# Convolution of three chunks in each of the first five own heads, forms behind heads six and seven, sums behind the eighth

## The diff under test

The convolutions of the 16 chunks are laid out as three in each of the first five own heads and one in the sixth, where there were two in each of the eight. The third convolution of a head stands behind the head's scans on VectorE; its tap on ScalarE stands behind the squares of q. The SiLU bursts stand behind heads two, four and six instead of three, six and eight. The first set of forms stays behind the sixth head, the second and the third both stand behind the seventh, and the sums of the first weights stand right behind the scans of the eighth.

```diff
-CONV_AT = {h: range(2 * h, 2 * h + 2) for h in range(H1)}
-FORM_AT = {5: (0, (0, 0), (4, 1)), 6: (1, (0, 0), (0, 1)), 7: (2, (4, 0), (4, 1))}
-SILU_AT = {2: range(0, 5), 5: range(5, 11), 7: range(11, 16)}
+CONV_AT = {h: range(min(3 * h, NCH), min(3 * h + 3, NCH)) for h in range(H1)}
+FORM_AT = {5: [(0, (0, 0), (4, 1))], 6: [(1, (0, 0), (0, 1)), (2, (4, 0), (4, 1))]}
+SILU_AT = {1: range(0, 5), 3: range(5, 11), 5: range(11, 16)}
...
                     E.tensor_tensor_scan(z, gbc[:, h:h + 1].broadcast_to((128, SUB)), z,
                                          sc[:, SUB - 1:SUB] if s else carry[:, h:h + 1],
                                          ALU.mult, ALU.add).then_inc(S["mscan"], 1)
-                if h in FORM_AT:
-                    m, x, y = FORM_AT[h]
+                if len(CONV_AT[h]) == 3:
+                    conv(CONV_AT[h][2])
+                if h == H1 - 1:
+                    att_sums(0)
+                for m, x, y in FORM_AT.get(h, ()):
                     for p in range(4):
                         att_form(two(aforms[m][:, p * NTOK:(p + 1) * NTOK]), p, lnpair(x[0] + p, x[1]),
                                  lnpair(y[0] + p, y[1]), ALU.add)
-            att_sums(0)
             E.wait_ge(S["mq"], 2 * H1)
```

## The computation

```python
h = layernorm(x)
x_conv = silu(causal_conv4(h) + conv_b)          # per channel, 4 taps
q, k = l2norm(h @ Wq.T), l2norm(h @ Wk.T)        # per head, 16 heads of 128
v, gate = h @ Wv.T, sigmoid(x_conv @ gate_w.T + gate_b)
S[t] = gamma * S[t-1] + k[t] * v[t]              # scan over time
x = x + layernorm((gate * S * q) @ Wo.T)
h = layernorm(x)
x = x + fwht(silu(h @ W1.T) * (h @ W3.T)) @ W2.T
```

## Baseline

| | |
|---|---|
| Time, median of 3 | 2143.98 us (2143.45 to 2144.89) |
| The profiled execution's own time | 2147.29 us |
| Its span, slowest core | 2145.7 us (all cores: 2135.4 to 2145.7) |
| TensorE matmul busy | 2079.8 us, 97% of the span |
| VectorE busy | 1448.3 us, 67% |
| ScalarE busy | 696.7 us, 32% |
| Granted TensorE clock, mean per core | 0.994 to 0.996 |

### One profiled run, no edit

One profiled execution on the slowest core, in us unless ns is written; L12 is line 12 of the kernel. 1 busy time (PEld: TensorE's weight loads), 2 busy tenths in 40 slices (PEclk: granted clock), 3 DMA queues, 4 the chain that ended last, 5 costly groups with the idle time before them and its releaser, 6 DMA issues.

```text
span 2145.7 us, 29086 instructions; the slowest of 8 cores (2135.4 to 2145.7 us)
## 1 busy us (share of the span) xinstructions
PE 2079.8 (97%) x9422; PEld 939.9 (44%) x9614; DVE 1448.3 (67%) x2291; ACT 696.7 (32%) x1106; POOL 179.7 (8%) x344
## 2 busy tenths in 40 slices
PE   5999999989999999999999999999999999999999
PEld 2444444434444444444444444444444444444444
DVE  4768866786666127743888898888888885444442
ACT  3355346645555465421233332223333100000000
POOL 2000000000000100111000000000000000000000
PEclk9999999999999999999999999999999999999999
DMA  9844444434444974789854644444444756555552
GB/s 153 222 70 69 79 70 78 69 59 69 89 81 78 239 133 66 122 132 147 203 114 82 156 88 91 79 83 92 82 79 88 159 111 131 110 111 117 118 118 60
DMA packets 65731, 230.60 MB, mean 107 GB/s; under 512 B 6448, under 2 KB 6576, under 8 KB 64560
## 3 DMA queue, kind: packets, MB, share of 16 engines
q0 software_dynamic: 48960, 178.28, 48.6%
q1 hardware_dynamic: 16624, 50.44, 7.2%
HBM read 385.98 MB, written 20.97 MB: 190 GB/s over the span
## 4 chain that ended last, share of the span: by engine, by line
PE 81%; DVE 8%; issue 4%; DMA 3%; ACT 3%; DVEq 0%; POOL 0%; ACTq 0%; POOLq 0%
PE ps L774 29%; PE ps L379 26%; PE ps L787 18%; PE ps L560 5%; DMA xcv<-w 1%; PE ps L725 1%; DVE rc L866 1%; DMA wring<-w 1%; DMA att<-xdup 1%; DMA wring<-wv 1%; DVE att L893 0%; DVE att L869 0%; DVE rc L1254 0%; DVE xcv L869 0%; PE ps L421 0%
## 5 line engine op out<-in xcount | busy, mean ns | idle before, releaser
L379 PE MATMUL ps<-xcv,wring 128*128 128x512 bf16 x1127 | 252.5, 379 | 2.1 <-DVE xcv L869 0.7
L379 PE MATMUL ps<-att,wring 128*128 128x512 bf16 x1005 | 227.2, 379 | 1.1
L787 PE MATMUL ps<-x_sb,wring 128*128 128x512 bf16 x943 | 216.1, 379 | 0.9
L774 PE MATMUL ps<-xcv,wring 128*128 128x512 bf16 x848 | 203.3, 380 | 3.9 <-ACT sc L1693 3.0
L1736 POOL DMA_DIRECT2D wring<-w x208 | 109.7, 530 | 1144.8 <-PE ps L774 587.8
L774 PE MATMUL ps<-xcv,lnx 128*128 128x512 bf16 x846 | 203.4, 380 | 1.1 <-issue 0.2
L774 PE MATMUL ps<-lnx,wring 128*128 128x512 bf16 x847 | 202.6, 379 | 0.9
L379 PEld LDWEIGHTS ps<-xcv,wring 128*128 128x128 bf16 x1152 | 111.9, 98 | 136.4 <-issue 2.3
L379 PE MATMUL ps<-lnx,wring 128*128 128x512 bf16 x752 | 169.0, 379 | 0.5
L379 PEld LDWEIGHTS ps<-att,wring 128*128 128x128 bf16 x1024 | 100.1, 98 | 120.8
L1254 DVE TENSOR_TENSOR rc<-wring 128x512 bf16<-128x512 bf16 x60 | 25.5, 425 | 181.2 <-DMA wring<-w 180.1
(11 more groups left out here) (258 smaller groups left out, 2837.3 us busy)
## 6 DMA issues: line engine op xcount, KB each, us to landing
wring<-w POOLq DMA_DIRECT2D x208, 512.0 KB, 5.8
x_sb<-x SPq DMA_DIRECT2D x4, 4096.0 KB, 30.7
wring<-wk POOLq DMA_DIRECT2D x28, 512.0 KB, 5.9
wring<-wv POOLq DMA_DIRECT2D x28, 512.0 KB, 6.0
wring<-wq POOLq DMA_DIRECT2D x16, 512.0 KB, 5.8
wring<-wg POOLq DMA_DIRECT2D x16, 512.0 KB, 7.2
wring<-wo POOLq DMA_DIRECT2D x16, 512.0 KB, 11.8
res<-x_sb SPq DMA_DIRECT2D x8, 1024.0 KB, 30.0
```

What stands on the lines that cost most here:

```text
L379: mm = E.matmul(bank(bk), wv[:, c * 128:(c + 1) * 128], rhs(c), start=(c == 0), stop=(c == NCH - 1), skip_group_check=True)
L774: mm = E.matmul(bank(QB[v][out[m]]), lhs[m][:, c * 128:(c + 1) * 128], RHS[m][:, c * SUB:(c + 1) * SUB], start=(n < 4 and c == 0), stop=(c ...
L787: return E.matmul(bank(2 * (d % 2) + s), wbuf(L2[4 * d + u])[:, g * 512 + i * 128: g * 512 + (i + 1) * 128], half(hid_dn(c), s), start=fir ...
```

## On the chip

Change in run time: -0.30%.

The changed kernel takes 0.9970 of the time before (95% interval 0.9959 to 0.9981), 6.4 us of 2144. The profiled one took 2138.66 us with a span of 2137.1 us on the slowest core.

What follows compares the result with a forecast made beforehand. The prediction took TensorE to bound the stretch from 279 to 449 us, with a wait of 8.49 us for VectorE behind it; 11 us gained less 3.8 us of new stalls gave 7 us, so 2137 us, range 2132.5 to 2141.5.

Steps and rivals of the forecast that it cites:

- the eight subtractions: VectorE's subtractions ahead of the third product of the pairs: should still be in time for it; no size given.
- two stalls behind the SiLU bursts: Behind heads two and four, a third tap of 1.13 us ahead of the bursts: about 0.5 and 3.3 us new stalls.
- The sum of the stalls: New TensorE stalls behind heads two and four, subtracted from the 11 us gain as 3.8 us.
- the hand-off: From the last own head to the pairs' first products: nearly all of 8.49 us and 2.5 us slow matmuls saved, 11 us.
- its way to the slow side: TensorE stalls 3 to 4 us in each of five heads and its clock falls too, about 2150 us; slower 0.05.
- The other side: VectorE falls behind in every three-convolution head, taps hold the norms, TensorE stalls 3 to 4 us each: about 2150 us; slower 0.05.

## Afterwards

### Why the prediction was right, and where it was short

The forecast was a gain of 7 us, to 2137 us; the comparison shows 6.4 us (4.1 to 8.8 by its interval), and the median is 2138.66.

**The main cause.** Before the change VectorE worked almost without a break (one wait of 0.74 us) through the last of the eight heads, two convolutions of 4.0 us included, and then a form of 2.47 us, so that the sums which the first product of the pairs needs came 8.49 us after TensorE had finished its last q group; behind this wait the clock stood at its lower level for a while. With the convolutions in the first heads that wait is gone. From the start of the last two q groups to the third product it took 22.25 us before (441.75 to 464.00 on core 2) and 11.30 us after (448.58 to 459.88 on core 3): 10.95 us, where the forecast had 11, of them 8.5 for the wait and an estimated 2.5 for the clock. The start of the third product in the kernel before, on core 2:

```profile
464.00 1.89 PE L560 MATMUL ps<-lnx,wring 128*128 128x512 bf16 x8
```

The forecast that the eight subtractions would be in time for the third product held but for a wait of 0.35 us, which is in the 11.30. With the convolutions and bursts alone moved, the wait was 1.85 us; with forms and sums alone moved it was 8.48 us, and the time 2147.39 beside 2147.7. So the convolutions are the condition, and the order of forms and sums removes the rest, 2.41 us of the way to the third product (184.92 us with the convolutions and bursts alone, 182.51 with both).

**The cost in the early heads.** The forecast expected two stalls behind the SiLU bursts, about 0.5 us behind head two and 3.3 behind head four, because the tap of a third convolution stands ahead of the burst and waits for a VectorE that is late from the first burst. Measured were 0.24 and 3.42 us, the second made of 2.03 us of waiting for VectorE, 1.15 us of tap and the 0.24 us that such a burst cost before. Without the first burst the second found VectorE in step, and the stall was 1.27 us with the burst itself unchanged.

**The term that was missing.** The sum of the stalls had no price for the clock behind the new one. The 16 matmuls after it took 5.30 us instead of 3.62, at a mean granted clock of 0.68, so 1.68 us more were lost on most cores. With it the sum is 10.95 for the hand-off, less 3.42 and 1.68, while the wait of 0.24 us behind head two takes the place of the one of the same size in the kernel before: 5.85 us, against 5.67 measured from the first own matmul to the third product on core 3. The forecast named this fall of the clock only in its way to the slow side.

**What did not come.** The other side, about 2150 us, wanted a stall of 3 to 4 us in each of the five heads with three convolutions. VectorE did stay late in these heads, but that alone held up TensorE nowhere: with the later two bursts moved behind heads six and seven, ScalarE's taps still waited 2.35 and 2.02 us for it, and no wait of TensorE in the own heads was over 0.24 us. That kernel took 2136.98 us beside 2147.7 for the kernel before on the same chip, 10.7 us less. So of the 10.95 us that the hand-off gave, the changed kernel handed back about 5 (4.86 us on core 3 up to the third product) to the place of one burst.

The rest of the kernel passed the gain on: from the third product to the end, the shortest core took 1673.35 us before and 1673.0 after. In either kernel one core of each pair takes some 4 to 8 us longer there, and the time goes by the longer ones; the cause of that stays open.

### What to carry to other kernels

When one engine hands over to the next stage late, look at what it still does in the last step before the hand-over: work that is not needed there belongs in earlier steps where the engine has slack, and reordering inside the last step brought nothing while it was full (a wait of 8.48 us instead of 8.49). The work that is moved must not stand ahead of a long burst on another in-order engine: a small late piece, harmless elsewhere, delays the whole burst and all that waits behind it (3.42 us here, where a burst of the same length cost 0.24 with no such piece ahead of it). Put long bursts behind steps that have no such piece, and price a stall of TensorE with the clock that may fall after it.

### What was not expected of the hardware

The same stall did not cost the same on all cores. After the wait of 3.4 us in the changed kernel the clock held on core 5 (16 matmuls in 3.61 us, granted clock 1.00), fell on core 3 (16 in 5.30 us), and on core 4 stayed low longer (15 in 6.12 us). These are the timelines of TensorE at the wait and right behind it, first of core 5, then of core 4:

```profile
376.47 0.38 PE L512 MATMUL ps<-sk,ones 128*128 128x512 bf16 x1 [3.41 <-ACT ra L1448]
376.68 3.61 PE L379 MATMUL ps<-lnx,wring 128*128 128x512 bf16 x16
```

```profile
375.32 0.59 PE L512 MATMUL ps<-sk,ones 128*128 128x512 bf16 x1 [3.41 <-ACT ra L1448]
375.69 6.12 PE L379 MATMUL ps<-lnx,wring 128*128 128x512 bf16 x15
```

With the convolutions and bursts alone moved, the same wait was followed by a held clock on cores 5 and 7. Waits of 1.85 and 1.27 us were followed by a full clock on every core, and the wait of 8.5 us of the kernel before by slow matmuls on every core. The Trainium skill, "TensorE: Matmul & The Clock Gate", section "What's actually happening", says that the clock knows only 1.2 and 2.4 GHz and that the moment at which it rises varies because the chip's watching does not start with the kernel. It says this of a kernel's first rise; cores that differ after the same wait would fit it, but no run here shows the cause. With two levels only, the mean of 0.68 over 5.4 us is a stretch at the lower level and a stretch at the full one.
